# Graph layer on one core: ten more buffers for gathered edge rows, and the message sums moved between two groups of picks

## Chip, cores and metric

One NeuronCore of a Trainium2 chip runs the whole kernel. The metric is the device time of one execution in microseconds (us), the median of several runs.

## The reference

The input is a table x of 100000 nodes with 96 features, 25000 edges (src, dst, sorted by dst) and 64 features for each edge. All is fp32.

```
h      = relu(layernorm(x))
concat = [h[src], h[dst], edge_attr]                 # 25000 x 256
gated  = sigmoid(concat @ W_e + b_e) * softplus(concat @ W_n + b_n)
h_new  = segment_sum(gated, dst) / max(segment_sum(1, dst), 1)
out    = x + h + h_new
```

Every node row has to be normalised and written (out = x + h), and the rows that are the destination of an edge get a sum added.

## The kernel before, in words

The work is cut into 49 steps. A step holds 4 tiles of 128 edges (TB = 4) and a chunk of 2048 node rows (16 rows of 128 partitions). All engines run the same loop over steps with fixed offsets, each with its instructions written out in a fixed order by hand (the functions named step), and they meet at semaphores only.

- SyncE loads node chunks and edge attributes and stores the finished node rows x + h.
- GpSimd (from L386) issues the indirect DMAs. For edge step i it issues four gathers (L400), each of 128 rows x[src], into edge_x[i % 4]; there are four such buffers (NS = 4), and the gathers of step i wait for edge_norm_done of step i - 4 (L397), that is until ScalarE has normalised the rows that lay in the buffer. Behind them stand four scatters (L414) for step i - 5 (LAG = 5): they add the finished rows of final to out in DRAM, and they wait for final_done.
- VectorE computes the statistics of node and edge rows (L720, L836), normalises 3 of 16 node rows (L811, L816), adds x to h (node_sum, L791), builds the one-hot and equality matrices, multiplies gate and softplus into messages (L742), and divides the sums by the counts into final (L734).
- ScalarE normalises the other 13 node rows (L481) and the gathered edge rows (src_h, L511), copies results out of PSUM (dst_t, L499; src_t; attr_t), and applies the activations (L543, L548, L553, L495). Within a step its order is: gate exponent, src_h, the copy of the first picks, four node rows, src_t and attr_t, the copy of the second picks, and then the other node rows between the activations.
- TensorE fetches h[dst] without a gather: since dst is sorted, a matmul of a block of node rows with a one-hot window of 64 columns picks the rows that the edges need (L988). Sixteen blocks make a chunk: the first eight (picks(d, 0)) and the second eight (picks(d, 1)). Both use the same PSUM tile pick_ps, so the second eight wait until ScalarE has copied out the first. Where a window lies depends on the data: sixteen places are loaded from SBUF into TensorE's registers ahead of each eight picks (places_of, L978). Its order within a step (L1004 on) is: first picks, transposes of src_h and attr, second picks, sums, projection. The sums (L1000, L1001) multiply the messages of edge step i - 3 by the equality matrices, four tiles with two matmuls each; the projection z (L1053 to L1055) is concat @ [W_e, W_n], twelve matmuls.

In the trace an fp32 matmul shows as two pieces, so eight picks are "x16" and a step's eight sums are sixteen pieces in eight rows.

dst_t is a tile of 96 used partitions and 25424 columns that holds h[dst], transposed, for all edges; it fills from left to right as the steps go on. Its right half serves as scratch for the index work at the start (the function room).

The first chunks of nodes run LEAD = 3 steps ahead of the first edge step. A fallback for inputs that break the kernel's assumptions (pool.If and its like) is not run here.

Of the kernel before, what the change touches and what calls it, by code (L numbers as in the profile page):

```python
# [11 lines left out]
P = 128  # L12
# [4 lines left out]
TB = 4  # L17
# [6 lines left out]
NS = 4  # L24
NM = 3
FINALS = 4
LAG = 5
BY_DVE = 3
NEAR = 32
PAD = float(1 << 20)  # L30
# [16 lines left out]
CELLS = 2 * BLOCKS + 1  # L47
LINE = 4 * BLOCKS
LOWS = 3
LOOK = 4 * P  # L50
assert STEPS * TB == TILES and STEPS * CHUNK >= NODES > (STEPS - 1) * CHUNK and LOOK - P > REACH


def build(nc, x, src, dst, edge_attr, w_e, b_e, w_n, b_n, out, count_table, dst_pad, low_pad):
    ctx = ExitStack()
    with ctx:
        def sb(name, shape, dt=FP32):
            return ctx.enter_context(nc.sbuf_tensor(name, shape, dt))
# [7 lines left out]
        def sems(name, n=NS):  # L66
            return [sem(f"{name}{u}") for u in range(n)]
# [24 lines left out]
        src_idx = sb("src_idx", [P, TILES], I32)  # L92
        scatter_idx = sb("scatter_idx", [P, TILES], I32)

        dst_t = sb("dst_t", [P, TILES * P + REACH])
        place_row = dst_t[D:D + 1, 0:HALVES * LINE].bitcast(I32)
        room_at = [TILES * P // 2]

# [16 lines left out]
        look_i = room(LOOK, I32)  # L115
        fine = room((BLOCKS + 1) * LOOK).rearrange("p (q e) -> p q e", q=BLOCKS + 1)

        node_x = [sb(f"node_x{u}", [P, R, D]) for u in range(NS)]
        node_out = [sb(f"node_out{u}", [P, R, D]) for u in range(NS)]
        edge_x = [sb(f"edge_x{u}", [P, TB, D]) for u in range(NS)]  # L120
        attr = [sb(f"attr{u}", [P, TB, DE]) for u in range(NS)]
        src_h = [sb(f"src_h{v}", [P, TB, D]) for v in range(2)]
        dst_across = [sb(f"dst_across{v}", [P, TB, P], I32) for v in range(2)]
# [78 lines left out]
        attr_loaded = sems("attr_loaded")  # L202
        across_loaded = sems("across_loaded", 2)
        low_loaded = sems("low_loaded", LOWS)
        gathered = sems("gathered")
        node_stored = sems("node_stored")
        scattered = sems("scattered", FINALS)
        stats_done = sem("stats_done")
# [63 lines left out]
        r_msg_done = sem("r_msg_done")  # L272

        block = ctx.enter_context(nc.Block())

        def runs_step(i):
            return 0 <= i < STEPS
# [96 lines left out]
        def _(pool):  # L374
# [8 lines left out]
            nc.gpsimd.affine_select(out=ident[:, :], in_=ident[:, :], compare_op=ALU.not_equal, fill=1.0, base=0,  # L383
                                    pattern=[[-1, P]], channel_multiplier=1).then_inc(const_done, 1)

            def step(i):  # L386
                if i == 0:
                    pool.wait_ge(first_tile_done, 1)
                    pool.wait_ge(dst_stored, 16)
                    pool.sem_inc(pool_go, 1)  # L390
                    nc.gpsimd.indirect_dma_start(out=look_i, out_offset=None, in_=dst_pad,
                                                 in_offset=bass.IndirectOffsetOnAxis(ap=first_tile_i[:, :], axis=0)
                                                 ).then_inc(look_loaded, 16)
                if runs_step(i):
                    if i == 0:
                        pool.wait_ge(src_idx_done, 1)
                    wait(pool, edge_norm_done, i - NS + 1)  # L397
                    pool.sem_inc(pool_go, 1)
                    for t in range(TB):
                        nc.gpsimd.indirect_dma_start(  # L400
                            out=edge_x[i % NS][:, t, :], out_offset=None, in_=x,
                            in_offset=bass.IndirectOffsetOnAxis(ap=src_idx[:, i * TB + t:i * TB + t + 1], axis=0),
                        ).then_inc(gathered[i % NS], 16)
                j = i - LAG
                if runs_step(j):
                    wait(pool, final_done, j + 1)
                    if j == 0:
                        pool.wait_ge(scatter_idx_done, 1)
                    for c in ((0, 1) if j == 0 else (j + 1,)):
                        if runs_step(c):  # L410
                            pool.wait_ge(node_stored[c % NS], chunk_dmas(c))
                    pool.sem_inc(pool_go, 1)
                    for t in range(TB):
                        nc.gpsimd.indirect_dma_start(  # L414
                            out=out, in_=final[j % FINALS][:, t, :], in_offset=None,
                            out_offset=bass.IndirectOffsetOnAxis(ap=scatter_idx[:, j * TB + t:j * TB + t + 1], axis=0),
                            bounds_check=NODES - 1, oob_is_err=False, compute_op=ALU.add).then_inc(scattered[j % FINALS], 16)

            for i in range(STEPS + LAG):
                step(i)  # L420
            for u in range(FINALS):
                pool.wait_ge(scattered[u], 16 * TB * ((STEPS - 1 - u) // FINALS + 1))

# [38 lines left out]
        def _(act):  # L462
# [38 lines left out]
            def step(i):  # L501
# [6 lines left out]
                if runs_step(k):  # L508
                    wait(act, trans_done, k - 1)
                    for t in range(TB):  # L510
                        last = nc.scalar.activation(src_h[k % 2][:, t, :], edge_x[u][:, t, :], ACT.Relu,  # L511
                                                    bias=shift[u][:, t:t + 1], scale=rstd[u][:, t:t + 1])
                    last.then_inc(edge_norm_done, 1)
                if k == 0:
# [88 lines left out]
        def _(dve):  # L603
# [190 lines left out]
            def step(i):  # L794
# [33 lines left out]
                if 2 <= i + 3 < GROUPS:  # L828
                    one_hot(i + 3)
                if runs_step(i):  # L830
                    dve.wait_ge(gathered[i % NS], 16 * TB * (i // NS + 1))
                for r in range(TB):
                    if runs_step(d):
                        added = node_sum(d, r * QUARTER, (r + 1) * QUARTER)
                    if runs_step(i):
                        last = nc.vector.bn_stats(stats[:, r, :], edge_x[i % NS][:, r, :])  # L836
                if runs_step(d):
                    added.then_inc(node_sum_done, 1)
                if runs_rows(i):
# [127 lines left out]
        def _(pe):  # L967
# [36 lines left out]
            def step(i):  # L1004
                k, d, m = i - 1, i - 2 + LEAD, i - 3
                if i == 0:
                    pe.wait_ge(rows_f_done, 3)
                    nc.tensor.transpose(cols_ps[2][:, 0:P], index_rows_f[:, 2, 0, :], ident[:, :])
                    nc.tensor.transpose(cols_ps[2][:, P:TILES], index_rows_f[0:TILES - P, 2, 1, :],
                                        ident[0:TILES - P, 0:TILES - P]).then_inc(cols_done, 1)  # L1010
                if i == 1:
                    pe.wait_ge(cols_read, 2)
                    pe.wait_ge(weights_loaded, 16 * 10)
                    pe.wait_ge(ones_done, 6 + NM)
                if i == 2:
                    pe.wait_ge(violations_done, 1)
                    nc.tensor.matmul(total_ps, ones[:, :], violations[:, :], start=True, stop=True).then_inc(violations_summed, 1)
                if i == 3:
                    pe.wait_ge(flag_done, 1)
                if runs_step(d):  # L1020
                    if d == 0:
                        pe.wait_ge(place_loaded, 16)
                        pe.wait_ge(ones_done, 2)
                    at = places_of(2 * d)
                    wait(pe, node_norm_done, d + 1)
                    wait(pe, dve_norm_done, d + 1)
                    wait(pe, onehot_done, d + 2)
                    picks(d, 0, at)
                if runs_step(k):
                    wait(pe, edge_norm_done, k + 1)  # L1030
                    wait(pe, trans_out, k)
                    for t in range(TB):
                        last = nc.tensor.transpose(trans_ps[0:D, t, :], src_h[k % 2][:, t, :], ident[:, :])  # L1033
                    last.then_inc(trans_done, 1)
                    pe.wait_ge(attr_loaded[k % NS], 16 * (k // NS + 1) + (16 if k == STEPS - 1 else 0))
                    wait(pe, attr_out, k)
                    for h in range(2):
                        last = nc.tensor.transpose(attr_ps[:, h, :],
                                                   attr[k % NS][:, 2 * h:2 * h + 2, :].rearrange("p t f -> p (t f)"), ident[:, :])
                    last.then_inc(attr_trans_done, 1)  # L1040
                if runs_step(d):
                    picks(d, 1, places_of(2 * d + 1))
                if runs_step(m) and not ends(i, 1):
                    sums(m)
                if runs_step(k):
                    wait(pe, softplus_done, k - 1)
                    wait(pe, trans_out, k + 1)
                    wait(pe, attr_out, k + 1)
                    wait(pe, pick_out, 2 * min(k + 2, STEPS))
                    for t in range(TB):  # L1050
                        e = (k * TB + t) * P
                        z = z_ps[k % 2][:, t, 0:2 * D]
                        nc.tensor.matmul(z, src_t[0:D + 1, t, :], w_src[0:D + 1, :], start=True, stop=False)  # L1053
                        nc.tensor.matmul(z, dst_t[0:D, e:e + P], w_dst[0:D, :], start=False, stop=False)  # L1054
                        last = nc.tensor.matmul(z, attr_t[:, t // 2, :], w_attr[t % 2][:, :], start=False, stop=True)  # L1055
                    last.then_inc(z_done, 1)
                if ends(i, 0):
                    sums(i - 2)
# [57 lines left out]
```

## Time and profile before

| | us |
|---|---|
| median of 3 runs | 707.18 |
| lowest and highest | 705.89 to 710.12 |
| the profiled execution | 706.34 |
| its span, first to last instruction | 704.6 |
| mean granted TensorE clock | 0.903 |

The span is what the profile's rows add up to; the time of the same execution is 1.7 us longer. In the rows below a line such as L988 is a line of the kernel before, an arrow points from what is read to what is written, "x16" counts merged instructions, and square brackets give how long the engine was idle ahead of the row and what ended that. A duration of TensorE can reach over the start of the next row, since its matmuls are pipelined.

### The profile page before, as it was taken

To read this page: it belongs to the slowest core of one execution; us is meant where nothing else is said; L and a number is where in the kernel's file an instruction comes from. 1 tells how busy PE (TensorE), PEld (TensorE's weight loads), DVE (VectorE), ACT (ScalarE), POOL (GpSimd) and SP (SyncE) were. 2 spreads that over 40 slices of the span, in tenths; PEclk is the share of its full clock that TensorE was granted. 3 is DMA by queue.
4 is the path that set the end of the run, shared out by engine and by line. 5 is a ranking of instruction groups with operands and counts; after the bars stand their busy time and mean duration, and the time that the engine had idled before them with its cause. 6 is when DMAs were issued, how large, how long until landed. Compare 5 with 4: busy or idle time off the path is not lost.

```text
span 704.6 us, 15012 instructions
## 1 busy us (share of the span) xinstructions
PE 537.4 (76%) x3832; PEld 506.4 (72%) x3832; DVE 555.3 (79%) x2373; ACT 524.2 (74%) x1330; POOL 519.9 (74%) x404
## 2 busy tenths in 40 slices
PE   1158788888888887888888979889889788877730
PEld 0148688888788787777878879779878777776730
DVE  6977788888988999988888888988879778974420
ACT  1265797988979898979888878888788778884410
POOL 3603168888888888888888888788888887888885
PEclk9999898989989999989897987989889989998775
DMA  7548589797988989897887987978879869665332
GB/s 187 119 119 221 125 171 225 160 225 166 221 186 186 218 186 220 170 225 156 198 211 152 205 192 150 228 175 193 212 147 213 196 151 212 131 132 102 41 38 16
DMA packets 278379, 119.42 MB, mean 169 GB/s; under 512 B 261584, under 2 KB 268825, under 8 KB 278297
## 3 DMA queue, kind: packets, MB, share of 16 engines
q1 hardware_dynamic: 228798, 83.81, 48.0%
q0 software_dynamic: 34576, 18.40, 19.9%
q10 hardware_dynamic: 14922, 16.25, 8.3%
q8 instruction: 35, 0.57, 0.3%
q14 instruction: 48, 0.39, 0.2%
HBM read 71.36 MB, written 48.20 MB: 170 GB/s over the span
## 4 chain that ended last, share of the span: by engine, by line
POOL 43%; issue 17%; PE 16%; ACT 12%; DVE 5%; ACTq 3%; DMA 2%; POOLq 1%; DVEq 0%
POOL out L414 29%; POOL edge_x L400 14%; PE pick_ps L988 8%; ACT node_out L481 6%; ACTq L323 2%; DMA edge_x<-in_x,src_idx 2%; PE z_ps L1053 1%; PE z_ps L1054 1%; PE trans_ps L1033 1%; PE sums_ps L1000 1%; PE sums_ps L1001 1%; PE z_ps L1055 1%; ACT src_h L511 1%; ACT log1p L553 1%; ACT log1p L548 1%
## 5 line engine op out<-in xcount | busy, mean ns | idle before, releaser
L414 POOL DMA_INDIRECT out<-final,scatter_idx x196 | 323.1, 1649 | 78.4 <-issue 57.9
L481 ACT ACTIVATE node_out<-node_x,shift,rstd 128x96 f32<-128x96 f32 x637 | 260.6, 456 | 1.1 <-DVE shift L773 1.1
L400 POOL DMA_INDIRECT edge_x<-in_x,src_idx x196 | 194.4, 992 | 89.4 <-issue 57.0
L988 PE MATMUL pick_ps<-onehot,node_out 128*96 x1568 | 172.6, 269 | 111.8 <-ACT node_out L481 53.3
L988 PEld LDWEIGHTS pick_ps<-onehot,node_out 128*96 128x96 f32 x1568 | 159.3, 182 | 136.6 <-issue 136.6
L791 DVE TENSOR_TENSOR node_out<-node_out,node_x 128x384 f32<-128x384 f32 x196 | 106.9, 546 | 53.8 <-DMA edge_x<-in_x,src_idx 43.1
L720 DVE BATCH_NORM_STATS2 stats<-node_x 128x6 f32<-128x96 f32 x784 | 142.6, 245 | 0.0
L499 ACT ACTIVATE dst_t<-pick_ps 96x336 f32 x98 | 43.7, 446 | 95.5 <-PE pick_ps L988 81.6
L1053 PE MATMUL z_ps<-w_src,src_t 97*128 97x192 f32 x392 | 105.0, 351 | 0.0
L1054 PE MATMUL z_ps<-w_dst,dst_t 96*128 96x192 f32 x392 | 101.4, 341 | 0.0
L1055 PE MATMUL z_ps<-w_attr,attr_t 128*128 128x192 f32 x392 | 99.7, 336 | 0.0
L1000 PE MATMUL sums_ps<-messages,same 128*128 128x97 f32 x392 | 90.5, 318 | 3.7 <-DVE messages L742 3.7
L1001 PE MATMUL sums_ps<-messages,same_prev 128*128 128x97 f32 x392 | 89.2, 315 | 0.0
L511 ACT ACTIVATE src_h<-edge_x,shift,rstd 128x96 f32<-128x96 f32 x196 | 74.9, 453 | 1.7 <-DVE shift L773 1.7
L1000 PEld LDWEIGHTS sums_ps<-messages,same 128*128 128x128 f32 x392 | 72.6, 231 | 3.9 <-DVE messages L742 3.9
L1054 PEld LDWEIGHTS z_ps<-w_dst,dst_t 96*128 96x128 f32 x392 | 74.6, 203 | 0.0
L1055 PEld LDWEIGHTS z_ps<-w_attr,attr_t 128*128 128x128 f32 x392 | 73.1, 199 | 0.0
L1053 PEld LDWEIGHTS z_ps<-w_src,src_t 97*128 97x128 f32 x392 | 73.0, 207 | 0.0
L1001 PEld LDWEIGHTS sums_ps<-messages,same_prev 128*128 128x128 f32 x392 | 72.8, 231 | 0.0
L836 DVE BATCH_NORM_STATS2 stats<-edge_x 128x6 f32<-128x96 f32 x196 | 49.2, 252 | 6.8 <-DMA edge_x<-in_x,src_idx 6.8
L1033 PE MATMUL trans_ps<-ident,src_h 128*96 128x128 f32 x196 | 33.6, 298 | 16.7 <-ACT src_h L511 15.6
L811 DVE TENSOR_SCALAR node_out<-node_x,rstd,shift 128x96 f32<-128x96 f32 x147 | 40.6, 352 | 1.8
(117 smaller groups left out, 598.3 us busy)
## 6 DMA issues: line engine op xcount, KB each, us to landing
node_x<-in_x SPq DMA_DIRECT2D x48, 768.0 KB
out<-node_out SPq DMA_DIRECT2D x48, 768.0 KB
dst_across<-dst_pad ACTq DMA_DIRECT2D x49, 256.0 KB
attr<-in_edge_attr SPq DMA_DIRECT2D x48, 128.0 KB
edge_x<-in_x,src_idx POOLq DMA_INDIRECT x196
out<-final,scatter_idx POOLq DMA_INDIRECT x196
low_across<-low_pad ACTq DMA_DIRECT2D x44, 64.0 KB
node_x<-in_x SPq DMA_DIRECT2D x1, 624.0 KB
```

The lines of the kernel that those rows point to most:

```text
L400: nc.gpsimd.indirect_dma_start(out=edge_x[i % NS][:, t, :], out_offset=None, in_=x, in_offset=bass.IndirectOffsetOnAxis(ap=src_idx[:, i * ...
L414: nc.gpsimd.indirect_dma_start(out=out, in_=final[j % FINALS][:, t, :], in_offset=None, out_offset=bass.IndirectOffsetOnAxis(ap=scatter_id ...
L481: last = nc.scalar.activation(node_out[n % NS][:, r, :], node_x[n % NS][:, r, :], ACT.Relu, bias=shift[us][:, c:c + 1], scale=rstd[us][:, ...
L511: last = nc.scalar.activation(src_h[k % 2][:, t, :], edge_x[u][:, t, :], ACT.Relu, bias=shift[u][:, t:t + 1], scale=rstd[u][:, t:t + 1])
L720: last = nc.vector.bn_stats(stats[:, TB + r, :], node_x[c % NS][:, r, :])
L791: return nc.vector.tensor_tensor(node_out[d % NS][:, lo:hi, :], node_out[d % NS][:, lo:hi, :], node_x[d % NS][:, lo:hi, :], ALU.add)
L988: last = nc.tensor.matmul(pick_ps[0:D, bass.ds(to[b], WINDOW)], node_out[d % NS][:, h * BLOCKS + b, :], onehot[:, bass.ds(of[b], WINDOW)], ...
L1000: nc.tensor.matmul(sum_ps[:, t, :], same[:, t, :], cur, start=True, stop=False)
L1001: last = nc.tensor.matmul(sum_ps[:, t, :], same_prev[:, t, :], prev, start=False, stop=True)
L1053: nc.tensor.matmul(z, src_t[0:D + 1, t, :], w_src[0:D + 1, :], start=True, stop=False)
L1054: nc.tensor.matmul(z, dst_t[0:D, e:e + P], w_dst[0:D, :], start=False, stop=False)
L1055: last = nc.tensor.matmul(z, attr_t[:, t // 2, :], w_attr[t % 2][:, :], start=False, stop=True)
```

## The change

Three edits on the side of GpSimd and one on TensorE's.

1. Ten further buffers for gathered rows are laid into the right end of dst_t (columns 20688 to 24528), so there are fourteen. A buffer there may be used only by edge steps whose turn is over before dst_t is filled at that place: up to edge step 37 for the leftmost, up to 44 for the rightmost. Edge step i takes the buffer that has been free for longest.
2. GpSimd issues the gathers of the first fourteen steps ahead of the first scatter. From the fifth on they are paced: the gathers of steps 4 and 5 wait for the second statistics, those of 6 and 7 for the third, and so on up to the sixth, which is that of edge step 2.
3. The remaining 35 steps of gathers are spread evenly over the scatters of the first 42 steps, where before each step had one of both.
4. TensorE does the sums ahead of the second eight picks instead of behind them.

```diff
-LAG = 5
+SPARES = 10
+EARLY = NS + SPARES
+SPARE_COL = 20688
...
+        edge_x += [dst_t[:, SPARE_COL + v * TB * D:SPARE_COL + (v + 1) * TB * D].rearrange("p (t d) -> p t d", t=TB)
+                   for v in range(SPARES)]
...
+        edge_buffer, edge_reuse, edge_count, user = [], [], [], [-1] * (NS + SPARES)
+        for i in range(STEPS):
+            free = [b for b in range(NS + SPARES) if b < NS or i <= spare_until(b - NS)]
+            b = min(free, key=lambda b: (user[b], b))
+            edge_count.append(1 + edge_buffer.count(b))
+            edge_buffer.append(b)
+            edge_reuse.append(user[b])
+            user[b] = i
...
+        def gathers_before(j):
+            return min(STEPS, EARLY + -(-j * (STEPS - EARLY) // (STEPS - LEAD - 4)))
...
+            def gather(i):
                 if i == 0:
+                    pool.wait_ge(src_idx_done, 1)
+                wait(pool, edge_norm_done, edge_reuse[i] + 1)
+                pool.sem_inc(pool_go, 1)
+                for t in range(TB):
+                    nc.gpsimd.indirect_dma_start(
+                        out=edge_rows(i)[:, t, :], out_offset=None, in_=x,
...
+            look()
+            for i in range(EARLY):
+                if i >= NS:
+                    pool.wait_ge(stats_done, (i - NS) // 2 + 2)
+                gather(i)
+            i = EARLY
+            for j in range(STEPS):
+                while i < gathers_before(j) and edge_reuse[i] <= j + 2:
+                    gather(i)
+                    i += 1
+                scatter(j)
...
                     last.then_inc(attr_trans_done, 1)
+                if runs_step(m) and not ends(i, 1):
+                    sums(m)
                 if runs_step(d):
                     picks(d, 1, places_of(2 * d + 1))
-                if runs_step(m) and not ends(i, 1):
-                    sums(m)
```

scatter(j) is the code of the scatters as before. ScalarE (L511) and VectorE (L836) read the rows from the buffer of their step instead of edge_x[i % 4].

## Rows read from the trace of the kernel before

**Rows 1.** The chain that ended last, by engine, of the page.

```profile
POOL 43%; issue 17%; PE 16%; ACT 12%; DVE 5%; ACTq 3%; DMA 2%; POOLq 1%; DVEq 0%
```

**Rows 2.** GpSimd's timeline: start us, us, engine, line, op, tiles, idle ahead.

```profile
56.36 0.95 POOL L400 DMA_INDIRECT edge_x<-in_x,src_idx  x1 [23.55 <-ACT src_h L511]
...
91.56 1.63 POOL L414 DMA_INDIRECT out<-final,scatter_idx  x1 [18.98 <-DVE final L734]
```

**Rows 3.** The page's groups of GpSimd: busy us, mean ns | idle.

```profile
L414 POOL DMA_INDIRECT out<-final,scatter_idx x196 | 323.1, 1649 | 78.4 <-issue 57.9
...
L400 POOL DMA_INDIRECT edge_x<-in_x,src_idx x196 | 194.4, 992 | 89.4 <-issue 57.0
```

**Rows 4.** The waits: who waited for whom, us in total, times, longest.

```profile
DVE node_out L791 <- DMA edge_x<-in_x,src_idx: 43.1, 29, 6.2
POOL edge_x L400 <- ACT src_h L511: 30.6, 3, 23.5
...
POOL out L414 <- DVE final L734: 19.6, 3, 19.0
```

**Rows 5.** Two stretches in windows (PE, PEld, DVE, ACT, POOL, PEclk), and picks starting them.

```profile
94.00:275.70 181.70, 155.57 (x1171) 146.09 (x1171) 162.61 (x695) 158.90 (x406) 148.19 (x111) 0.94 0.88 196
...
500.00:590.00 90.00, 75.49 (x536) 71.55 (x535) 74.35 (x322) 73.17 (x186) 72.95 (x56) 0.89 0.83 188
...
93.89 1.57 PE L988 MATMUL pick_ps<-onehot,node_out 128*96 x16 [0.55 <-ACT node_out L481]
...
275.69 0.55 PE L988 MATMUL pick_ps<-onehot,node_out 128*96 x4 [0.56 <-ACT node_out L481]
```

**Rows 6.** TensorE's timeline over one step at full clock.

```profile
228.81 1.57 PE L988 MATMUL pick_ps<-onehot,node_out 128*96 x16 [0.56 <-ACT node_out L481]
...
231.16 0.38 PE L1038 MATMUL attr_ps<-ident,attr 128*128 128x128 f32 x2
232.56 1.57 PE L988 MATMUL pick_ps<-onehot,node_out 128*96 x16 [1.02 <-issue]
233.97 0.41 PE L1000 MATMUL sums_ps<-messages,same 128*128 128x97 f32 x2
...
235.78 0.52 PE L1053 MATMUL z_ps<-w_src,src_t 97*128 97x192 f32 x2
...
240.44 0.38 PE L988 MATMUL pick_ps<-onehot,node_out 128*96 x2 [0.55 <-ACT node_out L481]
```

**Rows 7.** The same step on ScalarE (first two rows) and VectorE.

```profile
234.25 0.45 ACT L499 ACTIVATE dst_t<-pick_ps 96x336 f32 x1 [0.76 <-PE pick_ps L988]
...
239.48 0.82 ACT L481 ACTIVATE node_out<-node_x,shift,rstd 128x96 f32<-128x96 f32 x2
...
231.00 0.56 DVE L742 TENSOR_TENSOR messages<-log1p 128x384 f32<-128x384 f32 x1
```

**Rows 8.** First and 45th final rows, a late group of sums, the last scatter.

```profile
90.03 0.55 DVE L734 TENSOR_TENSOR final<-sums_ps,inv_count 128x384 f32<-128x384 f32 x1
...
643.92 0.55 DVE L734 TENSOR_TENSOR final<-sums_ps,inv_count 128x384 f32<-128x384 f32 x1
...
649.15 0.58 PE L1000 MATMUL sums_ps<-messages,same 128*128 128x97 f32 x2
...
652.51 0.75 PE L1053 MATMUL z_ps<-w_src,src_t 97*128 97x192 f32 x2
...
696.43 1.57 POOL L414 DMA_INDIRECT out<-final,scatter_idx  x1 [0.30 <-issue]
```

**Rows 9.** First picks that wait for no engine: TensorE, ScalarE, VectorE.

```profile
206.36 1.57 PE L988 MATMUL pick_ps<-onehot,node_out 128*96 x16 [0.56 <-issue]
...
203.45 0.81 ACT L481 ACTIVATE node_out<-node_x,shift,rstd 128x96 f32<-128x96 f32 x2
...
205.18 0.48 DVE L816 TENSOR_SCALAR node_out<-node_out 128x288 f32<-128x288 f32 x1
```

**Rows 10.** Picks at the lower clock on TensorE.

```profile
32.18 2.82 PE L988 MATMUL pick_ps<-onehot,node_out 128*96 x16 [22.68 <-ACT node_out L481]
...
557.03 2.52 PE L988 MATMUL pick_ps<-onehot,node_out 128*96 x16 [1.93 <-ACT node_out L481]
```

More of the change, by code:

```diff
@@ L93, in build @@
         scatter_idx = sb("scatter_idx", [P, TILES], I32)
+        edge_x = [sb(f"edge_x{u}", [P, TB, D]) for u in range(NS)]
         dst_t = sb("dst_t", [P, TILES * P + REACH])
+        edge_x += [dst_t[:, SPARE_COL + v * TB * D:SPARE_COL + (v + 1) * TB * D].rearrange("p (t d) -> p t d", t=TB)
+                   for v in range(SPARES)]
         place_row = dst_t[D:D + 1, 0:HALVES * LINE].bitcast(I32)
@@ L116, in build @@
         fine = room((BLOCKS + 1) * LOOK).rearrange("p (q e) -> p q e", q=BLOCKS + 1)
+        assert room_at[0] <= SPARE_COL
         node_x = [sb(f"node_x{u}", [P, R, D]) for u in range(NS)]
         node_out = [sb(f"node_out{u}", [P, R, D]) for u in range(NS)]
-        edge_x = [sb(f"edge_x{u}", [P, TB, D]) for u in range(NS)]
         attr = [sb(f"attr{u}", [P, TB, DE]) for u in range(NS)]
@@ L204, in build @@
         low_loaded = sems("low_loaded", LOWS)
-        gathered = sems("gathered")
+        gathered = sems("gathered", NS + SPARES)
         node_stored = sems("node_stored")
@@ L274, in build, with spare_until, edge_rows @@
         block = ctx.enter_context(nc.Block())
+        def spare_until(v):
+            first_half = (SPARE_COL + v * TB * D - BEYOND - REACH) * 2 // GROUP + 1
+            return first_half // 2 - 2
+        edge_buffer, edge_reuse, edge_count, user = [], [], [], [-1] * (NS + SPARES)
[6 more added lines that the diff above has]
+            user[b] = i
+        def edge_rows(i):
+            return edge_x[edge_buffer[i]]
+        def gathers_before(j):
+            return min(STEPS, EARLY + -(-j * (STEPS - EARLY) // (STEPS - LEAD - 4)))
+        assert all(gathers_before(j) >= min(STEPS, j + 5) for j in range(STEPS))
         def runs_step(i):
@@ L384, in _ @@
                                     pattern=[[-1, P]], channel_multiplier=1).then_inc(const_done, 1)
-            def step(i):
-                if i == 0:
[L388 to L417, printed above, removed]
@@ L419, in _, with look @@
-            for i in range(STEPS + LAG):
-                step(i)
+            def look():
+                pool.wait_ge(first_tile_done, 1)
+                pool.wait_ge(dst_stored, 16)
+                pool.sem_inc(pool_go, 1)
+                nc.gpsimd.indirect_dma_start(out=look_i, out_offset=None, in_=dst_pad,
+                                             in_offset=bass.IndirectOffsetOnAxis(ap=first_tile_i[:, :], axis=0)
+                                             ).then_inc(look_loaded, 16)
@@ new lines, in gather @@
+            def gather(i):
+                if i == 0:
+                    pool.wait_ge(src_idx_done, 1)
+                wait(pool, edge_norm_done, edge_reuse[i] + 1)
+                pool.sem_inc(pool_go, 1)
+                for t in range(TB):
+                    nc.gpsimd.indirect_dma_start(
+                        out=edge_rows(i)[:, t, :], out_offset=None, in_=x,
+                        in_offset=bass.IndirectOffsetOnAxis(ap=src_idx[:, i * TB + t:i * TB + t + 1], axis=0),
+                    ).then_inc(gathered[edge_buffer[i]], 16)
@@ new lines, in scatter @@
+            def scatter(j):
+                wait(pool, final_done, j + 1)
+                if j == 0:
+                    pool.wait_ge(scatter_idx_done, 1)
+                for c in ((0, 1) if j == 0 else (j + 1,)):
+                    if runs_step(c):
+                        pool.wait_ge(node_stored[c % NS], chunk_dmas(c))
+                pool.sem_inc(pool_go, 1)
+                for t in range(TB):
+                    nc.gpsimd.indirect_dma_start(
+                        out=out, in_=final[j % FINALS][:, t, :], in_offset=None,
+                        out_offset=bass.IndirectOffsetOnAxis(ap=scatter_idx[:, j * TB + t:j * TB + t + 1], axis=0),
+                        bounds_check=NODES - 1, oob_is_err=False, compute_op=ALU.add).then_inc(scattered[j % FINALS], 16)
@@ L510, in step @@
                     for t in range(TB):
-                        last = nc.scalar.activation(src_h[k % 2][:, t, :], edge_x[u][:, t, :], ACT.Relu,
+                        last = nc.scalar.activation(src_h[k % 2][:, t, :], edge_rows(k)[:, t, :], ACT.Relu,
                                                     bias=shift[u][:, t:t + 1], scale=rstd[u][:, t:t + 1])
@@ L830, in step @@
                 if runs_step(i):
-                    dve.wait_ge(gathered[i % NS], 16 * TB * (i // NS + 1))
+                    dve.wait_ge(gathered[edge_buffer[i]], 16 * TB * edge_count[i])
                 for r in range(TB):
@@ L835, in step @@
                     if runs_step(i):
-                        last = nc.vector.bn_stats(stats[:, r, :], edge_x[i % NS][:, r, :])
+                        last = nc.vector.bn_stats(stats[:, r, :], edge_rows(i)[:, r, :])
                 if runs_step(d):
```

## The prediction

> **What bounds the kernel now.** I read, in this order: the chain that ended last, the GpSimd queue in order of time, the list of waits, one step on TensorE, ScalarE and VectorE, and the matmuls at either clock. The chain names GpSimd first [rows 1]. In its queue [rows 2] the reader sees two early holes: 23.55 us until the fifth step's gathers may start, because the four edge buffers are full until ScalarE has read step 0's rows, and 18.98 us until the first finished rows exist. From 91.56 us on it never stands still: every later idle piece is the 0.30 us between two of its instructions. A step of its work is 4 x (1.649 + 0.30) = 7.8 us of scatters and 4 x (0.992 + 0.30) = 5.2 us of gathers [rows 3], 13.0 us. From about 270 us on the other engines go at that pace, and VectorE waits 43.1 us in all for gathered rows [rows 4].
>
> Ahead of that they go at their own pace. From the first eight picks at 93.89 to those fifteen steps later at 275.69 [rows 5] is 181.8 us, 12.12 us a step, at a granted clock of 0.94. A step wholly at the upper level, 2.4 GHz, takes 240.44 - 228.81 = 11.63 us [rows 6]. What sets it: ScalarE copies out the second eight picks at 234.25 and then works without a hole until its node rows end at 239.48 + 0.82 = 240.30 [rows 7], 6.05 us; 0.14 us later TensorE starts the next first picks. From their start to the second picks is 3.75 us, from there to ScalarE's copy 1.69 us. The sum, 3.75 + 1.69 + 6.05 + 0.14 = 11.63, closes the loop. TensorE stands idle 0.55 us ahead of the first picks, so its own loop is the shorter.
>
> **The gathers.** Same number, same duration; only their place changes. GpSimd issues fourteen steps of them ahead of the first scatter, where it now issues six. The eight more are 8 x 5.2 = 41.6 us and fit into the two early holes of 30.6 + 19.6 = 50.2 us [rows 4]. The last pair of steps waits for the statistics of step 2, which VectorE makes one step, some 12 us, ahead of the first final rows at 90.03 [rows 8]; its 10.4 us just end by then. Behind these added waits stand only further gathers and the first scatter. After the first scatter 35 steps of gathers are left instead of 43: 41.6 us less on the queue that bounds. While they are spread out, GpSimd needs 7.8 + 5.2 x 35/42 = 12.1 us a step. If nothing else changed, VectorE's 43.1 us of waits would go, and ScalarE's loop would be next, at 12.12 us. Early transfers could delay the node loads of the fill. The first steps' rows come as now, so this can't gain; as the upper end I take the longest wait for a gather, 6.2 us [rows 4], once. I take 0, since no wait for a node load is among the waits.
>
> **Sums ahead of the second picks.** No instruction is added, but eight sums (sixteen pieces) move into the 3.75 us between first and second picks, which lie on ScalarE's loop. Between the picks are now the transposes, ending at 231.54, and a hole of 1.02 us in which nothing is waited for: TensorE's sequencer loads sixteen places from SBUF ahead of the second picks. The sums take 235.78 - 233.97 = 1.81 us [rows 6]. They cannot start ahead of the messages, done at 231.00 + 0.56 [rows 7], so I start them 2.75 + 0.15 = 2.9 us after the first picks. Second picks then start at 2.9 + 1.81 = 4.7 us if the sums hide the register load entirely, and at 5.7 if they hide nothing. A row between: at 206.36 the first picks start 0.56 us after the projection ends, though ScalarE's rows had ended at 203.45 + 0.81 and VectorE's at 205.66 [rows 9], so even 4 us of running matmuls hid only about half of such a load. I take 0.56: 2.9 + 1.81 + 0.56 = 5.27 us instead of 3.75, 1.52 us more, and a step of 13.15 us. The ends are 12.6 (hidden) and 13.6 (not hidden). Slower ends for the copy itself I exclude, for ScalarE is idle when it comes. Behind the wait for messages stand the second picks, and behind those ScalarE's copy, its node rows and the next first picks; VectorE's wait for the sums' counts goes, but that is not the loop.
>
> By the Trainium skill ("TensorE: Matmul & The Clock Gate", section "Architectural detail: the array is 16x 32x32, not 1x 128x128") TensorE's queue holds 64 entries; a sequencer that far ahead would hide the load behind sixteen pieces and their weights, 12.6 us a step. The row at 206.36 speaks against it.
>
> **The clock.** With the sums gone from behind the second picks, the projection ends 1.81 us sooner after them, and TensorE's idle piece ahead of the next first picks grows from 0.55 to 2.4 us. The trace shows what follows such holes: after 1.93 us of idle the sixteen pieces at 557.03 take 2.52 us instead of 1.57 [rows 10], which is the lower level, 1.2 GHz, for most of them. Between 500 and 590 us, where such holes are common, the granted clock is 0.89 [rows 5], 22% of 90 us at the lower level. Today the slow matmuls are mostly the projection, off ScalarE's loop. After the change they follow the long hole: picks, transposes, sums, all on it. Slow, picks take 2.82 [rows 10] instead of 1.57, sums 652.51 - 649.15 = 3.36 instead of 1.81 [rows 8]: 2.8 us, of which slow sums give back some of the load, say 2.5. The bounds are 0 in no step and 2.8 in each. I take half the steps: 1.25 us. The likeliest step is 13.15 + 1.25 = 14.4 us.
>
> **The sum.** First final rows at 90.0; 44 steps to those of edge step 44; then GpSimd's last five groups of scatters, 1.6 + 5 x 7.8 us; 704.6 - (696.43 + 1.57) = 6.6 us to the end [rows 8]. Span = 137.2 + 44 x step, where GpSimd isn't behind. (Now it is: final rows of step 44 are at 643.92, 12.59 us a step, which gives 691, and the missing 13.6 us are its backlog.) The step from which the change loses is therefore (704.6 - 137.2)/44 = 12.90 us. With 14.4 the span is 770.8. The profiled execution took 706.34, 1.7 us more than its span, and the median of the runs is 0.8 us above it: 773 us.
>
> **The rivals.** (a) The clock stays low through picks and sums in every step. For: each step has the 2.4 us hole. Against: some holes of this trace were followed by full speed. Step 13.15 + 2.8, less 0.5 of the register load that slow sums hide, 15.5 us: 822 us. The Trainium skill (same page, section "HAM oscillation — how this bites in real kernels") says that waits between groups of matmuls, if long enough, drop the clock anew at each group; by that rule this is the outcome. (b) The sums hide the load and the clock drops no more than between 94 and 276: 12.6 us and up to 12.12 - 11.63 = 0.5 us on top: 694 to 716. For: the hole at 232 is sequencer time. Against: the 206.36 row. (c) ScalarE's loop doesn't pass through the second picks, or the sums get out of its way: then the buffers' gain is had in full, 137.2 + 44 x 12.12 + 2.5 = 673 us. The sign turns where a step is 12.90 us. Against: 6.05 us without a hole. (d) The load is half hidden, and the clock costs as little as now: 13.15 + 0.5 us, 740. (e) The gathers are held by their waits and don't run early: with a step over 13 us GpSimd isn't the bound either way, so this moves no case.
>
> **How the numbers follow.** Chances: forecast (13.7 to 15.0 us) 0.40, (a) 0.27, (d) 0.15, (b) 0.13, (c) 0.05. A measurement of this kernel tells about 1% from no change, so slower is the first three less 0.02 that may come out as no change, 0.80; (b) is split, 0.07 faster and 0.06 the same, and (c) is faster: 0.12 faster, 0.08 the same. The forecast's own range is 742 to 800. The one for 8 in 10 goes down to 700 (into (b)) and up to 828, above (a).
>
> **What would show it.** Right: GpSimd without its 23.55 us hole, with real waits for final rows later on; no waits of VectorE for gathers; the sums right behind the transposes; ScalarE's copy of the second picks waiting 2 us or more a step (0.76 now); a 2 us hole ahead of the first picks; granted clock under 0.9. Wrong: second picks within 4.2 us of the first, a step under 12.9 us, or GpSimd still without holes after 100 us.

## The result and the profile after

The changed kernel takes 742.05 us (median of ten runs, 740.19 to 744.1) against 705.96 us for the kernel before on the same chips: a ratio of 1.051, with a 95% interval of 1.049 to 1.054. It is slower by 5%, 36 us. The forecast was 773 us, slower, with 700 to 828 as its range.

The page of the changed kernel, whose span is 738.6 us (span, granted clock in 40 slices, the chain by engine):

```profile
span 738.6 us, 15012 instructions
...
PEclk9999987987989797889799879879889879898885
...
PE 41%; ACT 38%; issue 6%; ACTq 6%; DVE 5%; POOL 2%; DMA 1%; POOLq 0%; DVEq 0%
```

GpSimd's 43% of the chain [rows 1] have become 2% (POOL in the row). The same number of instructions runs, but TensorE and ScalarE now make up the chain between them, in turns. Its waits, us in total, times, longest:

```profile
ACT dst_t L536 <- PE pick_ps L1025: 152.8, 68, 5.1
...
PE pick_ps L1025 <- ACT node_out L518: 119.2, 46, 22.6
DVE node_out L828 <- PE pick_ps L1025: 63.8, 42, 4.4
POOL out L442 <- DVE final L771: 77.8, 19, 7.6
```

VectorE's 43.1 us of waits for gathered rows [rows 4] are gone: no line of the list names a gather as what was waited for. GpSimd waits for final rows instead, 77.8 us. ScalarE and TensorE wait for one another. GpSimd's timeline at the place of the two holes [rows 2]:

```profile
31.27 0.99 POOL L428 DMA_INDIRECT edge_x<-in_x,src_idx  x1 [0.30 <-issue]
32.57 0.96 POOL L428 DMA_INDIRECT dst_t<-in_x,src_idx  x1 [0.30 <-issue]
...
91.54 1.63 POOL L442 DMA_INDIRECT out<-final,scatter_idx  x1 [6.88 <-DVE final L771]
```

The hole of 23.55 us is filled by gathers into the spare buffers (named dst_t, in which they lie), the one of 18.98 us has shrunk to 6.88, and the first scatter starts at 91.54 as before at 91.56. The buffers do what they should. One full-clock step on TensorE, to be laid beside [rows 6]:

```profile
259.49 1.57 PE L1025 MATMUL pick_ps<-onehot,node_out 128*96 x16 [1.06 <-ACT node_out L518]
...
261.88 0.38 PE L1075 MATMUL attr_ps<-ident,attr 128*128 128x128 f32 x2
262.13 0.46 PE L1037 MATMUL sums_ps<-messages,same 128*128 128x97 f32 x2
...
263.99 1.52 PE L1025 MATMUL pick_ps<-onehot,node_out 128*96 x16
265.35 0.54 PE L1090 MATMUL z_ps<-w_src,src_t 97*128 97x192 f32 x2
...
271.83 0.29 PE L1025 MATMUL pick_ps<-onehot,node_out 128*96 x1 [2.34 <-ACT node_out L518]
```

The sums stand right behind the transposes. The second picks start 4.50 us after the first, 3.75 before, and they start as the last sum ends: the hole of 1.02 us in which registers were loaded is gone. Ahead of the next first picks TensorE is idle for 2.34 us. The step is 271.83 - 259.49 = 12.34 us, 11.63 before. The same step on ScalarE, beside [rows 7]:

```profile
265.64 0.45 ACT L536 ACTIVATE dst_t<-pick_ps 96x336 f32 x1 [1.78 <-PE pick_ps L1025]
...
270.87 0.81 ACT L518 ACTIVATE node_out<-node_x,shift,rstd 128x96 f32<-128x96 f32 x2
```

From the copy to the end of the node rows it is 271.68 - 265.64 = 6.04 us, as before, and the wait ahead of the copy has grown from 0.76 to 1.78 us. The step after it, on TensorE:

```profile
271.83 2.05 PE L1025 MATMUL pick_ps<-onehot,node_out 128*96 x16 [2.34 <-ACT node_out L518]
273.67 1.06 PE L1070 MATMUL trans_ps<-ident,src_h 128*96 128x128 f32 x4
...
274.95 0.58 PE L1037 MATMUL sums_ps<-messages,same 128*128 128x97 f32 x2
...
276.16 0.39 PE L1038 MATMUL sums_ps<-messages,same_prev 128*128 128x97 f32 x2
...
277.28 1.50 PE L1025 MATMUL pick_ps<-onehot,node_out 128*96 x16
...
285.09 0.29 PE L1025 MATMUL pick_ps<-onehot,node_out 128*96 x1 [2.34 <-ACT node_out L518]
```

After the idle 2.34 us the picks take 2.05 us and the transposes 1.06 (0.65 in the step before): the clock has gone to its lower level, 1.2 GHz, and comes back within the sums, where a pair takes 0.39 again. This step is 13.26 us. In every fourth or fifth step the lower level lasts through the sums and the second picks:

```profile
249.62 0.63 PE L1037 MATMUL sums_ps<-messages,same 128*128 128x97 f32 x2
250.04 0.63 PE L1038 MATMUL sums_ps<-messages,same_prev 128*128 128x97 f32 x2
250.47 2.71 PE L1025 MATMUL pick_ps<-onehot,node_out 128*96 x16
```

Such a step is 15.6 us. In it the first picks still take 1.57 to 1.7 us: the lower level begins about where they end. The slow matmuls then fill TensorE's hole ahead of the next first picks down to 1.06 us, and the step behind it, shown first, is at full clock. The pattern of 12.3, 13.3, 13.5 and 15.6 us repeats through nearly the whole run. First and 45th final rows:

```profile
90.02 0.55 DVE L771 TENSOR_TENSOR final<-sums_ps,inv_count 128x384 f32<-128x384 f32 x1
...
690.00 0.55 DVE L771 TENSOR_TENSOR final<-sums_ps,inv_count 128x384 f32<-128x384 f32 x1
```

That is 13.64 us a step. With the prediction's formula, 137.2 + 44 x 13.64 = 737 us of span; it is 738.6.

### The profile page after: what moved, and what is told of

Same layout as the page of the kernel before. It is cut to its first block, busy times and chain, and to the rows that moved or that the text cites. A ratio compares the mean times of both kernels' runs of the same rounds, so it can differ in the third digit from the quotient of the medians.

```text
span 738.6 us, 15012 instructions
## 1 busy us (share of the span) xinstructions
PE 567.1 (77%) x3832; PEld 543.5 (74%) x3832; DVE 559.9 (76%) x2373; ACT 522.9 (71%) x1330; POOL 528.0 (71%) x404
## 4 chain that ended last, share of the span: by engine, by line
PE 41%; ACT 38%; issue 6%; ACTq 6%; DVE 5%; POOL 2%; DMA 1%; POOLq 0%; DVEq 0%
ACT node_out L518 19%; PE pick_ps L1025 17%; PE sums_ps L1037 8%; PE sums_ps L1038 7%; PE trans_ps L1070 6%; ACT log1p L590 5%; ACT log1p L585 5%; ACT log1p L580 4%; ACT src_h L548 4%; ACTq L351 3%; PE attr_ps L1075 2%; POOL out L442 2%; ACTq L607 2%; DVE dst_t L687 1%; DVE stats L757 1%
## 5 line engine op out<-in xcount | busy, mean ns | idle before, releaser
L442 POOL DMA_INDIRECT out<-final,scatter_idx x196 | 322.0, 1643 | 131.7 <-DVE final L771 77.8
L1025 PE MATMUL pick_ps<-onehot,node_out 128*96 x1568 | 180.6, 278 | 128.0 <-ACT node_out L518 119.2
L1025 PEld LDWEIGHTS pick_ps<-onehot,node_out 128*96 128x96 f32 x1568 | 169.3, 191 | 142.8 <-issue 142.8
L428 POOL DMA_INDIRECT dst_t<-in_x,src_idx x120 | 125.0, 1042 | 36.6 <-issue 36.3
L1037 PE MATMUL sums_ps<-messages,same 128*128 128x97 f32 x392 | 95.9, 336 | 3.7 <-DVE messages L779 3.7
L428 POOL DMA_INDIRECT edge_x<-in_x,src_idx x76 | 78.7, 1035 | 23.2 <-issue 23.2
L1037 PEld LDWEIGHTS sums_ps<-messages,same 128*128 128x128 f32 x392 | 81.7, 258 | 4.9 <-DVE messages L779 4.4
L1038 PEld LDWEIGHTS sums_ps<-messages,same_prev 128*128 128x128 f32 x392 | 78.2, 248 | 0.0
L907 DVE SCALAR_TENSOR_TENSOR log1p<-z_ps,log1p 128x384 f32<-128x384 f32 x49 | 27.3, 558 | 50.5 <-ACT log1p L590 50.4
L1070 PE MATMUL trans_ps<-ident,src_h 128*96 128x128 f32 x196 | 47.7, 391 | 10.3 <-ACT src_h L548 9.6
L548 ACT ACTIVATE src_h<-dst_t,shift,rstd 128x96 f32<-128x96 f32 x120 | 45.8, 452 | 0.0
```

Of the source, the lines that this page charges most:

```text
L428: nc.gpsimd.indirect_dma_start(out=edge_rows(i)[:, t, :], out_offset=None, in_=x, in_offset=bass.IndirectOffsetOnAxis(ap=src_idx[:, i * TB ...
L442: nc.gpsimd.indirect_dma_start(out=out, in_=final[j % FINALS][:, t, :], in_offset=None, out_offset=bass.IndirectOffsetOnAxis(ap=scatter_id ...
L1025: last = nc.tensor.matmul(pick_ps[0:D, bass.ds(to[b], WINDOW)], node_out[d % NS][:, h * BLOCKS + b, :], onehot[:, bass.ds(of[b], WINDOW)], ...
L1037: nc.tensor.matmul(sum_ps[:, t, :], same[:, t, :], cur, start=True, stop=False)
L1038: last = nc.tensor.matmul(sum_ps[:, t, :], same_prev[:, t, :], prev, start=False, stop=True)
```

## The experiments

### The buffers alone

```diff
                     last.then_inc(attr_trans_done, 1)
-                if runs_step(m) and not ends(i, 1):
-                    sums(m)
                 if runs_step(d):
                     picks(d, 1, places_of(2 * d + 1))
+                if runs_step(m) and not ends(i, 1):
+                    sums(m)
```

> The change without its TensorE edit: fourteen buffers and early gathers, sums behind the second picks as before. My theory: the gathers are worth what the loop of ScalarE leaves of them. The step is 12.12 us as between 94 and 276 in the kernel before, span 137.2 + 44 x 12.12 = 671, time 673 us, 4 to 5% under the kernel before; VectorE no longer waits for gathered rows. Rival: the early gathers collide with other transfers or only shift the backlog, then the time is 695 us or more.

670.08 us, a ratio of 0.948 (0.945 to 0.951) to the kernel before. The profiled execution took 677.83 us, 7.8 us more than the median. Its steps at full clock on TensorE:

```profile
350.05 1.62 PE L1025 MATMUL pick_ps<-onehot,node_out 128*96 x16 [0.55 <-ACT node_out L518]
...
353.80 1.57 PE L1025 MATMUL pick_ps<-onehot,node_out 128*96 x16 [0.97 <-issue]
...
361.69 0.55 PE L1025 MATMUL pick_ps<-onehot,node_out 128*96 x4 [0.56 <-ACT node_out L518]
```

3.75 us to the second picks and 11.64 us a step, as in [rows 6], but now up to the end of the kernel and not up to 270 us only. About every fourth step is longer here too, 14.4 to 15.9 us, with part of it at the lower clock. The gain that the buffers promise is real, and it is as large as the forecast's 673 us said. The edit on TensorE turns it round: 742.05 - 670.08 = 72 us.

### The moved sums alone

The edit on TensorE alone (edit 4 of the change), applied to the kernel before.

> The kernel before with only the sums moved ahead of the second picks; four buffers. My theory: the moved sums alone set the step of the changed kernel (13.65 us in its profile), and GpSimd, with 13.0 us of work a step, is hidden behind that, so the time is that of the whole change within 1%: 738 to 748 us, and VectorE hardly waits for gathered rows. Rival: the early gathers save something even there, then this kernel is slower than the whole change by 10 us or more.

739.32 us, a ratio of 1.048 (1.046 to 1.051). With the sums moved, ten more buffers gain nothing; the 2.7 us between the two kernels are as long as the longer end that the buffers' kernels have (below). Its waits:

```profile
ACT dst_t L499 <- PE pick_ps L988: 155.1, 67, 5.0
...
PE pick_ps L988 <- ACT node_out L481: 121.6, 47, 22.6
```

They are those of the changed kernel within 3 us. The two edits don't add up: each changes another bound, and only the one that binds counts.

### Matmuls in the hole

```diff
                     last.then_inc(z_done, 1)
+                    for _ in range(8):
+                        nc.tensor.matmul(attr_ps[:, 2, :], ident[:, :], ident[:, :], start=True, stop=True)
```

> The changed kernel with eight matmuls more in each step behind the projection, ident by ident into columns of a PSUM tile that nothing reads; nothing of the result depends on them. They are 1.8 us of work in the hole of 2.3 us ahead of the first picks. My theory: the hole makes the clock fall, so with it filled the clock stays up (granted over 0.95), every step is the 12.3 us of the full-clock steps in the changed kernel's profile, span 137.2 + 44 x 12.3 = 678, time 681 us, faster by 8% in spite of more work. Rival: the clock falls for another reason (the load of the step as a whole), then the time stays at 742 us or grows.

687.59 us against the changed kernel's 742.05 (0.973 against 1.051 as ratios to the kernel before): 392 more matmuls make it 54 us faster. Granted clock and one step of it:

```profile
PEclk9999999999999999999999999999999999999985
...
369.15 1.57 PE L1025 MATMUL pick_ps<-onehot,node_out 128*96 x16 [0.56 <-ACT node_out L518]
...
373.65 1.50 PE L1025 MATMUL pick_ps<-onehot,node_out 128*96 x16
...
381.46 0.72 PE L1025 MATMUL pick_ps<-onehot,node_out 128*96 x6 [0.56 <-ACT node_out L518]
```

The idle piece ahead of the first picks is 0.56 us, no slow picks are left from 96 us on, and a step is 12.31 us, which is the changed kernel's full-clock step. So the 1.3 us a step above 12.3 was the clock, and the clock fell because TensorE stood idle. The filling takes the hole away and adds work to the step at once, so it doesn't show that the length of this one hole decides. The time is nearly 7 us above the expected 681: some steps are 12.5 us, and the end takes longer (below).

That this hole is not the only cause shows in the kernel before:

```profile
191.37 1.57 PE L988 MATMUL pick_ps<-onehot,node_out 128*96 x16 [0.56 <-ACT node_out L481]
...
195.21 2.51 PE L988 MATMUL pick_ps<-onehot,node_out 128*96 x16 [0.96 <-issue]
```

With 0.56 us of idle ahead of the first picks and 0.96 us ahead of the second, the second picks are at the lower level, and the step, up to the first picks at 206.36 [rows 9], is 14.99 us. About every fourth step of that kernel is such a one.

### The register load ahead of the sums

```diff
+                if runs_step(d):
+                    at1 = places_of(2 * d + 1)
                 if runs_step(m) and not ends(i, 1):
                     sums(m)
                 if runs_step(d):
-                    picks(d, 1, places_of(2 * d + 1))
+                    picks(d, 1, at1)
```

> The changed kernel with the sixteen places of the second picks loaded into TensorE's registers ahead of the sums instead of behind them. In the changed kernel's full-clock steps the second picks start 1.8 us after the sums start, so the sums seem to hide the load entirely. If so (my theory now), the load ahead of them is paid again, some 0.9 us a step on ScalarE's loop: 44 x 0.9 = 40 us more, 775 to 790 us. Rival, the forecast's half-hidden load: the 0.56 us behind the sums would be given back, and the time stays within 1.5% of the changed kernel's 742 us.

792.73 us, a ratio of 1.123 (1.117 to 1.129): 51 us over the changed kernel, more than the 33 to 48 expected. A full-clock step on TensorE:

```profile
541.95 1.57 PE L1025 MATMUL pick_ps<-onehot,node_out 128*96 x16 [1.16 <-ACT node_out L518]
...
545.74 0.43 PE L1037 MATMUL sums_ps<-messages,same 128*128 128x97 f32 x2 [0.96 <-issue]
...
547.58 1.50 PE L1025 MATMUL pick_ps<-onehot,node_out 128*96 x16
...
555.39 0.89 PE L1025 MATMUL pick_ps<-onehot,node_out 128*96 x4 [2.35 <-ACT node_out L518]
```

The hole of about 1 us that stands ahead of the second picks in the kernel before now stands ahead of the sums, and the second picks start 5.63 us after the first: 1.1 us later than in the changed kernel, for a step of 13.44 us. In the changed kernel, then, the sums hide this load entirely. At full clock that is 44 x 1.1 = 48 us of the 51; the few that are left are for steps at the lower level. The rival, 742 us within 1.5%, is out.

### Half the sums ahead

```diff
                 if runs_step(m) and not ends(i, 1):
-                    sums(m)
+                    sums(m, 0, TB // 2)
                 if runs_step(d):
                     picks(d, 1, places_of(2 * d + 1))
+                if runs_step(m) and not ends(i, 1):
+                    sums(m, TB // 2, TB)
```

> The changed kernel with the sums of two of the four tiles ahead of the second picks and the other two behind. My theory: the step is the second picks' start plus 7.8 us, whatever stands ahead of them. Half the sums are 0.9 us; with the register load partly exposed the second picks start 3.8 to 4.3 us after the first, against 3.75 before and 4.5 at full clock in the changed kernel. The hole ahead of the first picks is 1.4 us, so the clock falls in some steps: step 12.2 to 12.8 us, time 675 to 705 us. Rival: the cost is in having sums there at all (their wait for the messages), not in their length: then the time is over 720 us.

691.81 us, a ratio of 0.980 (0.975 to 0.986). On TensorE:

```profile
562.64 0.39 PE L1038 MATMUL sums_ps<-messages,same_prev 128*128 128x97 f32 x2
563.61 1.63 PE L1025 MATMUL pick_ps<-onehot,node_out 128*96 x16 [0.58 <-issue]
...
571.55 0.63 PE L1025 MATMUL pick_ps<-onehot,node_out 128*96 x5 [1.44 <-ACT node_out L518]
```

Half the sums don't cover the load: 0.58 us of it stay open, and the second picks start 4.50 us after the first (at 559.11), as late as with all the sums ahead. In other full-clock steps it is 4.35, still later than the 3.8 to 4.3 expected. At full clock hardly anything is gained by halving: such a step is 12.2 to 12.5 us. What is gained is clock: the hole ahead of the first picks is 1.44 us instead of 2.34, the clock falls in about every third step only, and the slow steps are some 12.9 us, not 13.3 to 15.6. The rival, over 720 us, is out.

### Node rows in ScalarE's wait

```diff
-                if runs_step(d):
-                    pick_columns(d, 1, at[1])
                 if runs_step(n):
-                    norm_nodes(n, u, 4, 5)
+                    norm_nodes(n, u, 4, 8)
+                if runs_step(d):
+                    pick_columns(d, 1, at[1])
```

The calls for rows 5 and 6 further down go, and the one from row 7 begins at row 8.

> The changed kernel with ScalarE's order altered: four node rows (1.43 us) are normalised ahead of the copy of the second picks, in its wait, instead of behind it. My theory: the loop runs through that copy, so it gets shorter by these 1.43 us: 10.9 us at full clock, under GpSimd's 12.1 us a step, which then bounds: time 665 to 685 us. Rival: TensorE's own loop or VectorE is the bound of the changed kernel, then the time stays within 1% of 742 us.

668.9 us, a ratio of 0.950 (0.946 to 0.953), and 73 us under the changed kernel. On ScalarE:

```profile
432.24 1.54 ACT L518 ACTIVATE node_out<-node_x,shift,rstd 128x96 f32<-128x96 f32 x4
434.86 0.45 ACT L536 ACTIVATE dst_t<-pick_ps 96x336 f32 x1 [1.08 <-PE pick_ps L1021]
...
438.99 0.81 ACT L518 ACTIVATE node_out<-node_x,shift,rstd 128x96 f32<-128x96 f32 x2
```

This is a step at the lower clock. From the copy to the end of the node rows it is now 439.80 - 434.86 = 4.94 us instead of 6.04: 1.10 us less, not the 1.43 that the four rows take. The hole ahead of the first picks is down to 1.2 to 1.6 us, and the mean clock rises from 0.853 to 0.914, so part of the 73 us is clock. That four rows of work on another engine undo the whole loss shows that the loop runs through this copy. TensorE's own work and VectorE are not the bound of the changed kernel. After its first scatter GpSimd has no idle piece but its 0.30 us ones here: now its queue is the bound.

The same order of ScalarE with the sums behind the second picks:

> Buffers and early gathers, sums behind the second picks as before, and ScalarE normalises four node rows ahead of the copy of the second picks. My theory: ScalarE's wait of 0.8 us there goes and its loop falls under 11 us, so GpSimd's queue bounds: first scatter at 91.6 us, then 49 x 7.8 us of scatters and 35 x 5.2 us of gathers, 655, and 6.6 us to the end: span 662, time 663 to 669 us. Rival: VectorE or TensorE bounds at 12.1 us, then it stays at the 670 us of buffers alone or over.

673.14 us, 0.953 (0.948 to 0.958), a miss: no better than the buffers alone, as the rival said. Its steps go down to 10.7 us, but others are at the lower clock and 15 us long, and on the mean it is 12.1. In many of them the first picks start without any idle of TensorE ahead of them, so there its own work, slow in part, sets the step, and not ScalarE's loop.

### Both cures together

ScalarE's new order and four matmuls in the hole.

> The changed kernel with ScalarE's altered order and four more matmuls behind the projection that nothing reads, 0.9 us in the hole of 1.2 us ahead of the first picks. My theory: the clock stays up (over 0.97), TensorE's slow picks and sums go, and the time falls from 669 us only to GpSimd's bound: 663 to 668 us, with GpSimd without idle pieces after 92 us. Rival: the clock falls all the same, then 669 us or more.

670.07 us, 0.951 (0.946 to 0.955), 2 us over what was expected. Its clock and its chain:

```profile
PEclk9999999999999999999999999999999999997755
...
POOL 61%; issue 22%; DVE 6%; PE 5%; ACT 2%; POOLq 1%; DMA 1%; ACTq 0%; DVEq 0%
```

The clock stays up until the last slices (0.957 on the mean, not over 0.97) and GpSimd is the chain, without idle pieces but its 0.30 us ones from its first scatter at 92.6 us on. Yet the time is that of the node rows alone: the bound is now GpSimd's queue, and a faster TensorE buys nothing. The bound itself lies 6 us above the 662 us of span that I had worked out: 668.3 measured, of which 1 us more at the start, 2 to 3 in the queue and 2.9 at the end. I found no version clearly under the 668 to 670 us of the buffers alone.

### Four spare buffers instead of ten

Buffers alone, with SPARES = 4.

> Buffers alone (sums behind the second picks) with four spare buffers instead of ten: eight steps of gathers ahead of the first scatter, 41 left behind it. My theory: the gain of the buffers is work taken off GpSimd's queue behind 91.6 us, where it bounds: 91.6 + 49 x 7.8 + 41 x 5.2 = 687, and 7 to 9.4 us to the end: time 694 to 700 us, between the 705.7 us of the kernel before and the 670 us with ten, and GpSimd never idle after 92 us. Rival: what counts is how early each step's rows are there, and four more buffers are enough for that: 670 to 680 us.

700.81 us, 0.996 (0.993 to 0.999), at the upper end of what was expected. GpSimd's first scatter:

```profile
92.91 1.62 POOL L442 DMA_INDIRECT out<-final,scatter_idx  x1 [39.15 <-DVE final L771]
```

It stands idle for 39.15 us ahead of it, where the changed kernel stands for 6.88, and afterwards never longer than the 0.30 us between two instructions. Its queue from here on is as long as its gathers left to do: 41 steps of them 697.5 us of span, 35 steps (after_act_fill4) 668.3. The six steps are 29 us, 4.9 us each. (The two kernels differ in the order of TensorE and ScalarE too, but in both GpSimd's queue is without a hole after the first scatter.) The rival, early rows, is out.

### Ten unused semaphores

```diff
         gathered = sems("gathered")
+        unused = sems("unused", 10)
```

> The kernel before with ten more semaphores that nothing uses. In every profile of a kernel with the ten further buffers the span goes on for 9.4 us after the last scatter's instruction ends, against 6.6 us in the kernel before and with the sums alone moved; the buffers brought ten semaphores of their own. Theory: the end of the program takes some 0.28 us for each semaphore, so here it is 9.4 us too and the time 2 to 4 us above the kernel before. Rival: the buffers or the order of the gathers cause it, then the end stays at 6.6 us and the time within 1 us.

704.57 us, 1.001 (0.999 to 1.004): no change, and the end after the last scatter is 704.8 - 698.13 = 6.7 us. So unused semaphores don't lengthen it. Every kernel with the new gather code, the one with four spares and so only four more semaphores too, has 9.4 to 9.5 us there. What in it costs these 2.8 us stays open.

## Why the prediction was right, and where it was off

**Direction and cause.** Right, and shown: the loop goes from the first picks through the second ones and ScalarE's copy to the node rows and back. The 6.05 us from the copy to the node rows' end came back as 6.04 in the changed kernel, and shortening that piece gave back everything. Of the 72 us between the changed kernel and the buffers alone, filling TensorE's hole gives back 54. Of the signs that the forecast named, the wait of ScalarE's copy is 1.78 us at full clock, not 2 or more, and a full-clock step of 12.34 us lies under its 12.9; the mean step, 13.64, does not.

**The gathers.** Right. They fill the early holes, cost the fill nothing (first final rows at 90.02, before at 90.03; in the other runs between 89.7 and 92.0, and at 91.7 with the sums alone moved), and are worth 36 us where the sums are not moved (670 against the 673 worked out). Two sizes of them show that what they save is length of GpSimd's queue.

**The moved sums: the term that was mis-sized.** The forecast took the register load as half hidden behind the sums, 0.56 us, after a start of the sums at 2.9 us: second picks at 5.27 us, a full-clock step of 13.15. Measured were 2.64 us and no hole: 4.50 us and 12.34. The forecast had 0.81 us a step too much, 44 x 0.81 = 36 us, more than the 31 by which it missed. The place that I read the 0.56 from, the first picks at 206.36 [rows 9], was the wrong neighbour. Those picks stand behind a projection that the sequencer may have issued late; what held them is not shown. The Trainium skill's rule that I had set against it ("TensorE: Matmul & The Clock Gate", section "Architectural detail: the array is 16x 32x32, not 1x 128x128", a queue of 64 entries) was the better guide for sixteen pieces: nothing of the load is left behind them, so the sequencer must have run ahead. It isn't the whole account. With eight pieces, 0.9 us, ahead, only about 0.4 of the 0.96 us is hidden. The transposes, 0.86 us of work, stand ahead of the load in the kernel before, and about 1 us stays open behind them.

**The clock.** The term was 1.25 us a step, and 13.64 - 12.34 = 1.30 were measured. This is partly luck. I had half the steps slow at 2.5 us. In fact all but one in four or five are slow, most by 1 us, because the lower level ends within the sums, and some by 3.3. Those 3.3 us are not made up as I had it, of first picks (1.25) and sums (1.5): the first picks are hardly slow, the sums are 1.5 us longer, and the rest is the transposes, 0.5, and the second picks, 2.71 us instead of 1.50. The hole was forecast at 2.4 us and is 2.34. That idle time of TensorE is the cause was only argued from one row; the filled hole shows it. My reading that the slow matmuls before were mostly the projection, off ScalarE's loop, was wrong: in the slow steps it is often the second picks, as at 195.21, and such a step is 3 us longer.

**The rivals.** (a), the lower level through all of every step, failed because the level comes back within the step. The Trainium skill (same page, section "HAM oscillation — how this bites in real kernels") has waits between groups of matmuls drop the clock anew at each group, but it states this for longer waits than the 2.34 us here. So I went too far in writing that by its rule (a) is the outcome. Measured, these 2.34 us did drop the clock in nearly every step, but not at the price that I put on it. (b) had the load right and the clock wrong: its 12.6 us is closer to the full-clock step than mine. (d) was the nearest in time, 740 us, by two errors that cancel. (c) is in time what the change would have brought without the edit on TensorE.

## What to carry to other kernels

Before moving work on an engine, find the loop between engines that sets the step, and ask whether the new place lies on it. TensorE had time to spare in every step, yet 1.8 us of sums between two matmul groups that another engine alternates with cost 72 us, most of it through the clock, and four rows of work on that other engine gave them back. A relief of one bound and a load on the next don't add: measure each edit alone. An engine's own wait on the loop is the place for work that it would otherwise do behind that wait. It pays only where that loop is the bound: with the sums behind the second picks the same order of ScalarE gained nothing (673 against 670 us).

## What the runs showed of the hardware that I had not expected

- Work that computes nothing can pay for itself through the clock: eight matmuls a step that nothing reads took the time from 742 to 688 us.
- With 2.34 us of idle ahead of the first picks the clock fell in nearly every step (changed kernel), with 1.2 to 1.6 us in about every second (ScalarE's new order), with 1.44 us in about every third (half the sums), and with 0.56 us in none after 96 us (hole filled). The one hole doesn't tell it all: the kernel before has 0.56 us there and about 1 us ahead of the second picks, and falls in about every fourth step.
- A load of sixteen registers left TensorE idle for 0.96 to 1.02 us although 0.86 us of transposes run just ahead of it; how long the load itself takes isn't shown. Sixteen pieces and their weights more, 1.8 us, hide it entirely, and eight pieces, 0.9 us, leave 0.58 us.
- One step of gathers less, four instructions, left in GpSimd's queue is worth 4.9 us, though the DMA engines' mean busy share in the full-pace part of the kernel before was 0.88 [rows 5]: that is close to four times a gather's median 0.98 us and the 0.30 us ahead of it (5.1), so it reads as the issue, not the transfers, that bound. No run took the one apart from the other.
